# The q softmax written as a tanh, the last feed-forward tile cut in three chunks, fewer unread products and new instruction orders

## The edit

q's two logits are known as a difference, so softmax is (1 + tanh(half the difference)) / 2. Two tanh (in the table set with silu) replace two relu; the exp of q, the sum over the two codes and the product of that sum with kv's denominators go; log, exp and Newton step now take the running sum alone and write SBUF, not PSUM. The factor 1/2 moves to the eviction of the attention output. The floor of the block maxima is a scalar maximum and no longer a second reduction over a padded pair. Of batch 7, tile 0 is dequantised, transposed, evicted and multiplied in three chunks. Of 37 unread products 14 remain, all in the first group. All five engines' lists are put in a new order, with buffers changed to fit; the counts of the other calls are the same, GpSimd's all.

```diff
-        def q_relu(b, k):
-            nc.scalar.activation(q_rel[:, b % 2, :, 0:QC], qkv_in(k)[:, :, 0:QC], ACT.Relu)
-            return nc.scalar.activation(q_rel[:, b % 2, :, QC:HC], qkv_in(k)[:, :, 0:QC], ACT.Relu, scale=-1.0)
+        def q_tanh(b, k):
+            nc.scalar.activation(q_t[:, b % 2, :, 0:QC], qkv_in(k)[:, :, 0:QC], ACT.Tanh, scale=-0.5)
+            return nc.scalar.activation(q_t[:, b % 2, :, QC:HC], qkv_in(k)[:, :, 0:QC], ACT.Tanh, scale=0.5)
...
-        def q_exp(b, k):
-        def q_sum(k):
-        def denominators(b, k):
-        def den_log(b):
-        def den_guess(b, k):
-        def den_product(b, k):
-        def den_reciprocal(b, k):
...
+        def sum_log(b):
+            return nc.scalar.activation(den_ln[:, b % 2, :, :], k_sums(b), ACT.Ln, bias=tiny[:, 0:1])
+
+        def sum_guess(b):
+            return nc.scalar.activation(den_g[:, b % 2, :, :], den_ln[:, b % 2, :, :], ACT.Exp, scale=-1.0)
+
+        def sum_ratio(b):
+            return nc.vector.scalar_tensor_tensor(out=den_p[:, :, :], in0=k_sums(b), scalar=DEN_EPS, in1=den_g[:, b % 2, :, :], op0=ALU.add, op1=ALU.mult)
+
+        def sum_inverse(b):
+            return nc.vector.scalar_tensor_tensor(out=den_r[:, :, :], in0=den_p[:, :, :], scalar=2.0, in1=den_g[:, b % 2, :, :], op0=ALU.subtract, op1=ALU.mult)
+
+        def q_scaled(b):
+            return nc.vector.scalar_tensor_tensor(out=q_n[:, b % 2, :, :], in0=q_t[:, b % 2, :, :], scalar=1.0, in1=den_r[:, :, :], op0=ALU.add, op1=ALU.mult)
...
-            return nc.vector.tensor_reduce(x_max[:, b % 2, :], x_abs[:, :, :], AX.X, ALU.max)
+            return nc.vector.tensor_scalar(x_max[:, b % 2, :], x_abs[:, :], GRID_MAX * MIN_SCALE, None, op0=ALU.max)
...
+        def h_dequant_chunk(b, t, c, k):
+            width = (min((c + 1) * P, FF) - c * P) // BLOCK
+            first = t * HB + c * P // BLOCK
+            return nc.vector.tensor_tensor(blocks(hq[:, b % 2, t, chunk(c)], width), blocks(ps[:, k, chunk(c)], width), spread(h_max[:, b % 2, first:first + width], width), ALU.mult)
...
-            unread_products(18, 0).then_inc(unread_done, 1)
+            unread_products(14, 0).then_inc(unread_done, 1)
...
-            unread_products(3, 3).then_inc(unread_done, 1)
...
-            unread_products(2, 3).then_inc(unread_done, 1)
...
-            unread_products(2, 2).then_inc(unread_done, 1)
...
-            unread_products(3, 2).then_inc(unread_done, 1)
...
-            unread_products(3, 0).then_inc(unread_done, 1)
...
-            unread_products(3, 3).then_inc(unread_done, 1)
...
-            unread_products(3, 5).then_inc(unread_done, 1)
```

More of the change, by code:

```diff
@@ new lines, in _ @@
+            xq_evict(2, 4).then_inc(xqev_done, 1)
+            act.wait_ge(hrec_done, 2)
+            h_rscale(0, 1, 1).then_inc(hr_done, 1)
+            x_normalised_act(5).then_inc(xn_done, 1)
+            act.wait_ge(hrec_done, 3)
+            h_rscale(0, 3, 1).then_inc(hr_done, 1)
+            act.wait_ge(yh_done, 2)
+            h_square(0, 1, 1, 2).then_inc(sqh_done, 1)
+            sum_log(1).then_inc(denlog_done, 1)
+            act.wait_ge(xqT_done, 4)
+            xq_evict(3, 1).then_inc(xqev_done, 1)
@@ new lines, in _ @@
+            silu(2, 2, 0).then_inc(silu_done, 1)
+            act.wait_ge(gate_done, 13)
+            silu(2, 1, 2).then_inc(silu_done, 1)
+            silu(3, 1, 3).then_inc(silu_done, 1)
+            act.wait_ge(wT_done, 3)
+            w_evict(2, 7).then_inc(wev_done, 1)
+            act.wait_ge(hrec_done, 4)
+            h_rscale(1, 0, 2).then_inc(hr_done, 1)
+            act.wait_ge(yx_done, 5)
+            act.wait_ge(wev_done, 3)
+            x_square(4, 7).then_inc(sqx_done, 1)
+            v_evict(3, 5).then_inc(vev_done, 1)
@@ new lines, in _ @@
+            act.wait_ge(yh_done, 7)
+            act.wait_ge(h_done, 16)
+            h_square(2, 2, 2, 4).then_inc(sqh_done, 1)
+            x_normalised_act(7).then_inc(xn_done, 1)
+            act.wait_ge(hqT_done, 6)
+            hq_evict(1, 1, 0).then_inc(hqev_done, 1)
+            o_evict(2, 1).then_inc(ot_done, 1)
+            act.wait_ge(kshift_done, 5)
+            q_tanh(4, 2).then_inc(qtanh_done, 1)
+            nc.scalar.preload_act_table_set(LOG_SET)
+            k_exp(4, 2).then_inc(kexp_done, 1)
@@ L1159, in _ @@
-            h_square(2, 0, 2, 4).then_inc(sqh_done, 1)
+            x_square(6, 2).then_inc(sqx_done, 1)
+            act.wait_ge(hqT_done, 9)
+            hq_evict(2, 2, 3).then_inc(hqev_done, 1)
+            act.wait_ge(hrec_done, 9)
+            h_rscale(3, 0, 2).then_inc(hr_done, 1)
+            act.wait_ge(hqT_done, 10)
+            hq_evict(2, 3, 6).then_inc(hqev_done, 1)
+            v_evict(5, 4).then_inc(vev_done, 1)
+            act.wait_ge(hqT_done, 11)
+            hq_evict(2, 0, 6).then_inc(hqev_done, 1)
@@ new lines, in _ @@
+            act.wait_ge(yh_done, 10)
+            act.wait_ge(qtanh_done, 6)
+            h_square(3, 2, 2, 4).then_inc(sqh_done, 1)
+            silu(5, 0, 1).then_inc(silu_done, 1)
+            act.wait_ge(xqT_done, 7)
+            xq_evict(6, 2).then_inc(xqev_done, 1)
+            silu(5, 2, 0).then_inc(silu_done, 1)
+            act.wait_ge(silu_done, 22)
+            act.wait_ge(yh_done, 11)
+            h_square(4, 2, 2, 0).then_inc(sqh_done, 1)
+            act.wait_ge(oT_done, 4)
+            o_evict(3, 7).then_inc(ot_done, 1)
@@ new lines, in _ @@
+            act.wait_ge(hqT_done, 17)
+            hq_evict(4, 2, 2).then_inc(hqev_done, 1)
+            act.wait_ge(qh_done, 12)
+            act.wait_ge(yh_done, 13)
+            h_square(5, 0, 2, 6).then_inc(sqh_done, 1)
+            act.wait_ge(xqT_done, 8)
+            xq_evict(7, 4).then_inc(xqev_done, 1)
+            act.wait_ge(hqT_done, 18)
+            hq_evict(3, 3, 2).then_inc(hqev_done, 1)
+            act.wait_ge(yh_done, 14)
+            act.wait_ge(h_done, 27)
+            h_square(5, 2, 2, 0).then_inc(sqh_done, 1)
@@ new lines, in _ @@
+            act.wait_ge(denlog_done, 5)
+            sum_guess(4).then_inc(denguess_done, 1)
+            act.wait_ge(qkv_done, 7)
+            v_evict(6, 6).then_inc(vev_done, 1)
+            act.wait_ge(hqT_done, 21)
+            hq_evict(5, 0, 1).then_inc(hqev_done, 1)
+            hq_evict(4, 0, 4).then_inc(hqev_done, 1)
+            act.wait_ge(hqT_done, 22)
+            hq_evict(5, 2, 1).then_inc(hqev_done, 1)
+            act.wait_ge(yh_done, 15)
+            act.wait_ge(knegmax_done, 7)
@@ new lines, in _ @@
+            act.wait_ge(silu_done, 31)
+            h_square(6, 2, 2, 3).then_inc(sqh_done, 1)
+            act.wait_ge(oT_done, 5)
+            o_evict(4, 2).then_inc(ot_done, 1)
+            act.wait_ge(hrec_done, 17)
+            h_rscale(7, 2, 1).then_inc(hr_done, 1)
+            act.wait_ge(hqT_done, 24)
+            hq_evict(5, 1, 2).then_inc(hqev_done, 1)
+            act.wait_ge(hqev_done, 24)
+            act.wait_ge(yh_done, 17)
+            h_square(7, 2, 1, 2).then_inc(sqh_done, 1)
@@ new lines, in _ @@
+            h_square(7, 0, 1, 3).then_inc(sqh_done, 1)
+            act.wait_ge(oT_done, 6)
+            o_evict(5, 2).then_inc(ot_done, 1)
+            act.wait_ge(hqT_done, 26)
+            hq_evict(6, 1, 6).then_inc(hqev_done, 1)
+            act.wait_ge(resid_done, 5)
+            act.wait_ge(yh_done, 19)
+            h_square(7, 3, 1, 0).then_inc(sqh_done, 1)
+            act.wait_ge(hqT_done, 28)
+            hq_evict(6, 2, 2).then_inc(hqev_done, 1)
+            hq_evict(6, 3, 1).then_inc(hqev_done, 1)
@@ new lines, in _ @@
+            act.wait_ge(hqT_done, 29)
+            hq_evict_chunk(7, 0, 0, 7).then_inc(hqev_done, 1)
+            act.wait_ge(hqT_done, 30)
+            hq_evict(7, 2, 1).then_inc(hqev_done, 1)
+            h_rscale(7, 1, 1).then_inc(hr_done, 1)
+            act.wait_ge(kvtotal_done, 8)
+            sum_log(7).then_inc(denlog_done, 1)
+            act.wait_ge(denlog_done, 8)
+            sum_guess(7).then_inc(denguess_done, 1)
+            act.wait_ge(hqT_done, 32)
+            hq_evict_chunk(7, 0, 1, 0).then_inc(hqev_done, 1)
@@ new lines, in _ @@
+            dve.wait_ge(qkv_done, 2)
+            k_max_tiles(1, 6).then_inc(kmax_done, 1)
+            dve.wait_ge(ws_done, 2)
+            w_round(1, 1).then_inc(wgrid_done, 1)
+            dve.wait_ge(ws_done, 3)
+            w_round(2, 2).then_inc(wgrid_done, 1)
+            dve.wait_ge(sqx_done, 2)
+            x_shift(1, 0).then_inc(sx_done, 1)
+            dve.wait_ge(kmaxT_done, 2)
+            k_max_negated(1, 1).then_inc(knegmax_done, 1)
+            kv_products_psum(0, 4).then_inc(kvmpsum_done, 1)
@@ new lines, in _ @@
+            dve.wait_ge(sx_done, 2)
+            x_round(1, 0).then_inc(qx_done, 1)
+            x_absmax(2).then_inc(xabs_done, 1)
+            dve.wait_ge(kexp_done, 2)
+            kv_products_psum(1, 6).then_inc(kvmpsum_done, 1)
+            dve.wait_ge(xabs_done, 3)
+            x_floor(2).then_inc(xmax_done, 1)
```

(337 more changed lines are left out.)

1851 lines of the change are left out of this document (684 added, 1167 removed).

## The computation

```python
qkv = xn @ w_qkv.T                       # 16 heads of 8
q = einsum('bhtd,hcd->bhtc', q, code) * scale      # 2 codes for each head
k = einsum('bhtd,hcd->bhtc', k, code) * scale
q = softmax(q, axis=-1) * scale          # over the 2 codes
k_exp = exp(k - max(k over t))
kv = cumsum(k_exp * v) / (cumsum(k_exp) + 1e-9)    # running sums over the positions
attn = einsum('bhtc,bhtcd->bhtd', q, kv) @ w_out.T
# fp4 = quantise to a grid of 8 magnitudes in blocks of 16, and back
h = silu(fp4(xn) @ fp4(w_gate).T) * (fp4(xn) @ fp4(w_up).T)   # 352 wide
out = x + attn + fp4(h) @ fp4(w_down).T
```

## Where the time went without the edit

| what | value |
|---|---|
| median of 3 runs | 131.05 us (131.0 to 131.91) |
| the profiled execution's own time, its span | 131.78 us, 130.0 us |
| TensorE matmul, busy and instructions | 124.0 us (95%), 815 |
| VectorE | 119.7 us (92%), 283 |
| GpSimd | 114.3 us (88%), 123 |
| ScalarE | 103.9 us (80%), 267 |
| chain that ended last | TensorE 84%, ScalarE 12% |

### One profiled run, no edit

The page is one execution under the profiler, slowest core; times in us unless marked ns, Lnnn a source line. Parts: engine busy times, 40 slices in busy tenths (PEclk is TensorE's granted clock), DMA queues, the critical chain, the costliest instruction groups (busy, mean ns, idle before and its releaser), DMA issues.

```text
span 130.0 us, 2429 instructions
## 1 busy us (share of the span) xinstructions
PE 124.0 (95%) x815; PEld 104.5 (80%) x815; DVE 119.7 (92%) x283; ACT 103.9 (80%) x267; POOL 114.3 (88%) x123
## 2 busy tenths in 40 slices
PE   3998899999999999999999999999999999999992
PEld 3997877875768666699989868788898799999992
DVE  2798999999999899999999999999999999999921
ACT  0379999999999999899898999756984869748350
POOL 5467679689899999999999999999999999999740
PEclk9999999999999999999999999999999999999999
DMA  3896000000000000000020020002000200002042
GB/s 113 250 313 216 0 8 0 3 0 3 0 0 5 0 0 0 0 0 5 0 81 3 0 83 5 0 0 81 0 0 5 81 0 0 0 5 81 0 161 81
DMA packets 4363, 5.14 MB, mean 40 GB/s; under 512 B 576, under 2 KB 2432, under 8 KB 4352
## 3 DMA queue, kind: packets, MB, share of 16 engines
q1 hardware_dynamic: 3264, 4.44, 10.2%
q10 hardware_dynamic: 1088, 0.56, 1.4%
HBM read 2.90 MB, written 2.10 MB: 38 GB/s over the span
## 4 chain that ended last, share of the span: by engine, by line
PE 84%; ACT 12%; issue 1%; POOL 1%; DVE 0%; POOLq 0%
PE ps L587 17%; PE ps L511 14%; PE ps L514 14%; PE ps L569 8%; PE ps L633 6%; PE ps L577 5%; PE ps L378 5%; ACT xn L358 3%; PE ps L468 3%; PE ps L423 3%; PE ps L469 3%; PE ps L370 2%; PE ps L400 2%; PE ps L504 2%; ACT xn_t L374 1%; ACT L1002 1%
## 5 line engine op out<-in xcount | busy, mean ns | idle before, releaser
L587 PEld LDWEIGHTS ps<-wd_t,hq_t 128*128 128x128 f32 x192 | 23.6, 192 | 1.7 <-ACT hq_t L573 0.3
L587 PE MATMUL ps<-wd_t,hq_t 128*128 128x128 f32 x192 | 24.9, 275 | 0.0
L514 PE MATMUL ps<-wu_t,xq_t 128*128 128x352 f32 x64 | 24.0, 467 | 0.0
L511 PE MATMUL ps<-wg_t,xq_t 128*128 128x352 f32 x64 | 23.4, 468 | 0.3 <-ACT silu_sb L517 0.2
L532 POOL TENSOR_TENSOR yh<-h,h_r 128x704 f32<-128x704 f32 (+1 forms) x20 | 22.8, 1148 | 0.5 <-ACT h_r L529 0.3
L565 POOL TENSOR_TENSOR hq<-qh,h_max 128x704 f32<-128x704 bf16 (+1 forms) x19 | 22.1, 1166 | 0.7 <-DVE qh L548 0.7
L420 POOL TENSOR_TENSOR kv<-kv 128x288 f32<-128x288 f32 x24 | 19.2, 801 | 1.0 <-DVE kv L415 0.6
L573 ACT ACTIVATE hq_t<-ps 128x384 f32<-128x384 f32 x32 | 14.8, 490 | 5.1 <-PE ps L569 5.0
L520 DVE TENSOR_TENSOR h<-silu_sb,ps 128x352 f32<-128x352 f32 x32 | 15.8, 497 | 0.2 <-ACT silu_sb L517 0.2
L463 POOL TENSOR_TENSOR o_codes<-kv,q_n 128x1024 f32<-128x1024 f32 x8 | 15.8, 1975 | 0.0
L517 ACT ACTIVATE silu_sb<-ps 128x352 f32<-128x352 f32 x32 | 14.2, 462 | 1.6 <-PE ps L511 1.2
(11 more groups left out here) (123 smaller groups left out, 283.3 us busy)
## 6 DMA issues: line engine op xcount, KB each, us to landing
x_all<-x SPq DMA_DIRECT2D x8, 256.0 KB, 4.5
out<-x_all SPq DMA_DIRECT2D x7, 256.0 KB, 2.0
out<-x_all SPq DMA_DIRECT2D x4, 64.0 KB, 1.6
w_raw<-w_down ACTq DMA_DIRECT2D x1, 176.0 KB, 4.4
w_raw<-w_up ACTq DMA_DIRECT2D x1, 128.0 KB, 3.2
w_raw<-w_gate SPq DMA_DIRECT2D x1, 128.0 KB, 3.0
wqk_raw<-w_qkv ACTq DMA_DIRECT2D x1, 128.0 KB, 4.8
wqkv_t<-w_qkv ACTq DMA_DIRECT2D x1, 64.0 KB, 4.5
```

Source lines behind the costliest of these rows:

```text
L511: return nc.tensor.matmul(ps[:, k, 0:FF], xq_t[:, b % 2, t * P:(t + 1) * P], wg_t[:, :], start=True, stop=True)
L514: return nc.tensor.matmul(ps[:, k, 0:FF], xq_t[:, b % 2, t * P:(t + 1) * P], wu_t[:, :], start=True, stop=True)
L587: last = nc.tensor.matmul(ps[:, k, t * P:(t + 1) * P], hq_t[:, b % 2, t, c * P:(c + 1) * P], wd_t[:, c * P:(c + 1) * P], start=(first and ...
```

## On the chip

Slower: a run takes 3.2% more time than it did.

The changed kernel takes 135.44 us (135.25 to 135.84, 4 runs) against 131.3 us for the kernel before beside it: a ratio of 1.032, 95% interval 1.028 to 1.036. It is slower by about 4.1 us.

A forecast was written before the change was run, and what follows sets the result against it. No single engine was taken to bound the kernel; GpSimd's unchanged work left only its idle time and the tail to gain. 131.05 - 1.0 - 1.8 gave about 128.2 us, range 125.6 to 131.0 us.

The forecast's parts named there:

- the VectorE term: On VectorE, the sum over the codes and the denominators' product come off, 2.3 and 2.7 us; the chunks return a few tenths.
- a shorter floor beside them: On VectorE, the floor of the block maxima was to get shorter as well; no size given.
- GpSimd's idle time: GpSimd idles 4.9 us; a little over a third, 1.8 us, goes as lightened VectorE and TensorE feed it sooner.
- The rival that I named: TensorE's clock falls between 10 and 30 us without fillers: about 133 us; chance 0.13 for slower by over 1%.
- GpSimd loses nothing: GpSimd's 114.3 us of work stay, so time falls only by its idling and a shorter tail.
- The gain I counted: Whole kernel: 1.8 us from GpSimd's idle time and 1.0 us from the tail, off 131.05 us.
- the tail term: After GpSimd's end at 125.0 us, span end 130.0: one tile, not three, left to finish, counted as 1 us.
- the 23 fillers: TensorE's 23 unread products, two instructions each, come off, about 5.1 us; part of that only filled waits.
- the 0.7 us wait before its last instructions: GpSimd idles 0.7 us before its last three instructions, part of the 4.9 us of idle time.

## Afterwards

### Why the prediction was wrong

**The main cause.** The change moves one operand of three VectorE instructions for each batch (sum_ratio, sum_inverse and q_scaled) from PSUM to SBUF, so that each reads two SBUF operands, and turns one reduction (the floor of x's block maxima) into a tensor_scalar. An instance of these that starts while GpSimd is running an instruction mostly waits for that instruction to end, and GpSimd runs nearly all the time. Their work grew by 8.2 us, from 8.2 to 16.4, against 5.0 us of VectorE work that the change removes; the other 0.9 us of VectorE's rise is not in these groups. So VectorE's total rose from 119.7 to 123.8 us in a span in which it was already the fullest engine beside TensorE, and the kernel went from 131.3 to 135.44 us. With the three instructions reading one operand each (without the Newton step and q's factor) the changed kernel took 131.0 us, with the floors put back as well 130.25 us. From the other side, the kernel before with nothing but the exps' results moved to SBUF, so that its own three instructions read two SBUF operands, took 137.81 us (1.048 of its time, interval 1.042 to 1.053), and with nothing but the new floors 1.007 of its time.

**The wait is GpSimd's instruction, not the memory.** sum_ratio takes 272 ns at best and 1,141 at worst, for the same 128 elements. In the changed kernel's trace 14 of the 24 instances of the three instructions took 0.50 to 1.14 us, and each of the 14 ended about 0.15 us after the GpSimd instruction that was running when it started; the other 10 took 0.27 to 0.29 us. The longest sum_ratio, from 100.46 to 101.60 us, ends 0.14 us after a GpSimd instruction that ran from 100.08 to 101.46. The page "SBUF — State Buffer" of the Trainium skill, section "Who interferes with whom", states this rule: a VectorE instruction with two SBUF inputs contends with a GpSimd instruction that reads SBUF, and whichever issues first holds the shared ports for its whole length; it counts tensor_scalar among the forms that can contend and says that tensor_reduce on trn2 never does. The trace agrees: sum_ratio with two SBUF operands takes 646 ns in the mean, the tensor_scalar 426, and the reductions put in sum_ratio's place stay within 265 to 285. That GpSimd is held in its turn shows only in single instructions that met one of the three: two running sums of 0.89 and 0.91 us where the median is 0.80, and a scaling of x of 1.23 where it is 1.06.

**The step that failed** is the VectorE term. The forecast took off 5.0 us and "a shorter floor beside them", and its sum, which goes by GpSimd's idle time alone, needed VectorE to feed GpSimd sooner. The floor got longer (0.204 to 0.426 us), and the three instructions, whose change of place the diff states, were left at their old price. VectorE's work changed by +4.1 us and not by about -5, and it fed GpSimd later. Rows of the kernel before could not price the new form, because there every VectorE instruction of this chain that read two tensors had one of them in PSUM; an unpriced form beside a GpSimd that is busy for 19.7 of 20 us should have been the rival, in place of the one that I named.

**The rival that I named** was that TensorE's clock would fall to its lower level between 10 and 30 us without the fillers. In the changed kernel it did not come: the clock stayed at 1.00 in all four executions, so it has no part in the 4.1 us. It did come in two of the four executions of the variant with the one-operand instructions and the old floors, for about 3.4 us of the profiled one, and these took about 1.4 us longer than the two at full clock. The price that I gave, 133 us if 4 us of work took twice as long, did not say why only about 2 of the 4 us would show.

**GpSimd loses nothing: right, but it was made to wait.** Its work stayed (114.3 and 115.0 us). But its product with q waited 3.8 us, in seven places, for the scaled q that VectorE delivered late; in the kernel before this wait was nil.

**The gain I counted.** I forecast 2.8 us, 1.8 of it from GpSimd's idle time and 1 from the tail. With the three instructions on one operand and the old floors, the changed kernel was about 1.5 us faster than before in the median, and about 2.2 us in the two executions at full clock, so the size was not far off once the waits are out. The two terms were not borne out as stated. In the profile, one at the lower clock, GpSimd ended 1.4 us earlier, close to the 1.8, but by some luck: about half of it is the 0.7 us wait before its last instructions, which is gone, and none is from the stretch between 10 and 30 us, where it was busy for 15.16 us against 15.78. The time from GpSimd's end to the end of the span was 5.8 us against 5.0, so the tail term had the wrong sign. That the 23 fillers and the 5 us of VectorE work that came off did not fill GpSimd's idle time early on is seen at the full clock too: with only the three instructions on one operand, and the tensor_scalars left in, it was busy for 16.02 us between 10 and 30 us, 0.24 us more than before. How the gain divides among orders, fillers and the chunked tile was not tried.

### What to carry to other kernels

Before a VectorE operand is moved from PSUM to SBUF, count the SBUF operands that the instruction then has, and look at how busy GpSimd is: with two, each instance can wait for the GpSimd instruction that is running, here 0.1 to 0.6 us in the mean of an instruction and up to 1.2 us. With one operand left in PSUM, or as a reduction that reads one operand, these 128 x 128 instructions took about 0.27 us in every kernel here. A list of removed instructions is no gain until each remaining one has been priced again in its new form.

### What was not expected of the hardware

A tensor_scalar on 32 elements per partition took from 158 to 1,261 ns, over the changed kernel and the variants, while a reduction of twice as many elements in its place took 190 to 211. The tensor_scalar that waits ended 0.03 to 0.05 us after GpSimd's instruction, the two-operand form about 0.15 us after it. In the changed kernel one tensor_scalar did not wait at all: it took 0.17 us in the middle of a GpSimd instruction that takes 1.01 us for 4 elements per partition; why is not shown.

The mean cost of the two-operand form differed between kernels: the instruction that writes den_p took 646 ns in the changed kernel (a scalar_tensor_tensor) and 828 in the kernel before with its operands moved (a tensor_tensor), 13.0 us of work against 13.7 for the three instructions. The long instances beside GpSimd's instructions say that this depends on what GpSimd is running when each starts; form and order were not tried apart.
